# Fifty-two narrow products of zeros behind TensorE's warm-up

## The diff under test

Behind the eight wide products of zeros, 52 more are issued, over 64 columns in place of 512, with the same 128x128 weights of zeros and into the same bank. The wait for the setup's load comes behind them, as it came behind the eight. `KQ1` is of type fp32r.

```diff
+SMALL_ZEROS = 52
...
             pe.wait_ge(s["kq1_zero"], 1)
             for _ in range(WARM_UP):
                 mm(pb[3][:, :], KQ1[:, 0, :], KQ1[:, :, :].rearrange("p r e -> p (r e)"), start=True, stop=True)
+            for _ in range(SMALL_ZEROS):
+                mm(pb[3][:, 0:64], KQ1[:, 0, :], KQ1[:, 0, 0:64], start=True, stop=True)
 
 
             pe.wait_ge(s["setup_in"], 16)
```

## What the kernel has to compute

```python
x = x + _L0_ffn_ref(_L0_cond_ref(x, cond_128, ...), ...)   # convolution along the rows, then W_org and 8 experts' LoRA
x = x + _L1_ffn_ref(_L1_cond_ref(x, cond_128, ...), ...)   # mixing by attended kernels, then 64 gated experts
x = x + _L2_ffn_ref(_L2_cond_ref(x, cond_128, ...), ...)   # convolution, then W and a gated delta
x = x + _L3_ffn_ref(_L3_cond_ref(x, cond_128, ...), ...)   # mixing, then W and 16 scaled adapters
return x
```

```python
ctx = jnp.einsum('nd,od->no', c, c_weight)
out = out + ctx[:, :, None] + bias[None, :, None]
```

## The kernel as it stood

| | |
|---|---|
| time, median of 3 runs | 428.55 us (428.23 to 429.86) |
| the profiled execution's own time | 430.35 us |
| its span | 428.4 us |
| TensorE (PE) busy | 418.1 us, 98% of the span |
| TensorE weight loads (PEld) busy | 317.5 us, 74% |
| VectorE (DVE) busy | 263.2 us, 61% |
| TensorE in the chain that ended last | 90% |

### Its profile

The page is one execution under the profiler, slowest core; times in us unless marked ns, Lnnn a source line. Parts: engine busy times, 40 slices in busy tenths (PEclk is TensorE's granted clock), DMA queues, the critical chain, the costliest instruction groups (busy, mean ns, idle before and its releaser), DMA issues.

```text
span 428.4 us, 9022 instructions
## 1 busy us (share of the span) xinstructions
PE 418.1 (98%) x3636; PEld 317.5 (74%) x3636; DVE 263.2 (61%) x581; ACT 124.2 (29%) x298; POOL 79.6 (19%) x68
## 2 busy tenths in 40 slices
PE   7799999999999999999999999999999999999996
PEld 5487777868777788888888888776766567677785
DVE  3863583137118314768665767585779987777771
ACT  2275320112122015214242252220424333353150
POOL 4036710240060024000100101000000144044040
PEclk9899999999999999999999999999999999999999
DMA  8995350022001000002102015059330000021222
GB/s 272 309 384 138 76 147 2 0 67 81 0 0 50 0 2 26 0 2 75 50 28 98 2 50 172 2 173 293 94 99 2 2 0 2 2 75 51 99 76 98
DMA packets 31732, 33.20 MB, mean 77 GB/s; under 512 B 5814, under 2 KB 22582, under 8 KB 31160
## 3 DMA queue, kind: packets, MB, share of 16 engines
q1 hardware_dynamic: 31280, 32.11, 23.8%
q10 hardware_dynamic: 288, 0.57, 0.4%
q0 software_dynamic: 128, 0.00, 0.0%
HBM read 23.76 MB, written 8.91 MB: 76 GB/s over the span
## 4 chain that ended last, share of the span: by engine, by line
PE 90%; DVE 3%; DMA 2%; ACT 2%; issue 1%; SPq 0%; DVEq 0%; ACTq 0%
PE bank L1182 24%; PE bank L1184 22%; PE bank L1183 22%; PE bank L1193 6%; PE bank L1442 3%; PE bank L1584 2%; PE bank L1462 2%; ACT F L533 2%; PE bank L1206 1%; DVE y_lo L900 1%; PE bank L1529 1%; DMA xf<-scratch_x 1%; PE bank L1471 1%; PE bank L1530 1%; PE bank L1472 1%
## 5 line engine op out<-in xcount | busy, mean ns | idle before, releaser
L1182 PE MATMUL bank<-wa_hi,y_hi 128*128 128x512 f32 x192 | 78.6, 409 | 0.0
L1183 PE MATMUL bank<-wa_lo,y_hi 128*128 128x512 f32 x192 | 75.3, 392 | 0.0
L1184 PE MATMUL bank<-wa_hi,y_lo 128*128 128x512 f32 x192 | 75.2, 391 | 0.0
L1182 PEld LDWEIGHTS bank<-wa_hi,y_hi 128*128 128x128 f32 x192 | 36.2, 189 | 14.9 <-issue 5.1
L1184 PEld LDWEIGHTS bank<-wa_hi,y_lo 128*128 128x128 f32 x192 | 36.2, 189 | 7.9
L1183 PEld LDWEIGHTS bank<-wa_lo,y_hi 128*128 128x128 f32 x192 | 36.4, 190 | 7.0 <-issue 0.2
L630 POOL TENSOR_TENSOR st_lo<-F,st_hi 128x512 fp32r<-128x512 f32 x16 | 20.5, 1291 | 91.3 <-ACT st_hi L416 91.3
L738 DVE TENSOR_TENSOR x<-bank,x 128x512 f32<-128x512 f32 (+1 forms) x48 | 31.9, 676 | 9.1 <-PE bank L1184 9.0
L712 DVE TENSOR_TENSOR F<-bank,ctx_b 128x512 f32<-128x512 f32 x28 | 17.4, 683 | 25.8 <-PE bank L1193 25.8
L754 DVE TENSOR_TENSOR F<-bank,coef 128x512 f32<-128x512 f32 x16 | 10.9, 690 | 35.0 <-PE bank L1184 35.0
L385 ACT ACTIVATE y_hi<-y_all 128x512 fp32r<-128x512 f32 x28 | 15.3, 619 | 53.8 <-DVE y_all L719 53.8
(11 more groups left out here) (202 smaller groups left out, 752.1 us busy)
## 6 DMA issues: line engine op xcount, KB each, us to landing
xf<-in_x SPq DMA_DIRECT2D x16, 256.0 KB, 5.2
x<-in_x SPq DMA_DIRECT2D x4, 1024.0 KB, 18.4
scratch_x<-x SPq DMA_DIRECT2D x16, 256.0 KB, 2.1
xf<-scratch_x SPq DMA_DIRECT2D x16, 256.0 KB, 3.9
out_x<-x SPq DMA_DIRECT2D x16, 256.0 KB, 2.1
x<-in_worg SPq DMA_DIRECT2D x1, 1024.0 KB, 7.6
raw_dn<-in_lora_dn SPq DMA_DIRECT2D x1, 1024.0 KB, 11.6
raw_up<-in_lora_up SPq DMA_DIRECT2D x1, 1024.0 KB, 15.0
```

Of the source, the lines that this page charges most:

```text
L1182: mm(out, lh, rh, start=first, stop=False, skip_group_check=True)
L1183: mm(out, lh, rl, start=False, stop=False, skip_group_check=True)
L1184: return mm(out, ll, rh, start=False, stop=last, skip_group_check=True)
```

## Expected

TensorE, busy 98% of the span, was taken as the bound. The first real product slips about 4.3 us (2.8 at the lower step), part comes back; of a 1 to 4 us loss it took 2.7: 431.2 us, range 428.9 to 434.2.

## Timing with the edit

Change in run time: +1.8%.

The changed kernel took 439.31 us (median of 4 runs, 437.19 to 440.63), beside 429.21 us for the kernel before (median of 4, 428.23 to 430.6). The ratio is 1.0178, with a 95% interval of 1.0115 to 1.0242: slower, by 7.6 us by the ratio and by 10.1 us by the medians.

What follows compares the result with a forecast made beforehand.

Steps and rivals of the forecast that it cites:

- the pause further down: Middle of the second convolution: TensorE stands still for 2.49 us, released by nothing in the profile; taken for late instructions.
- The gap in which TensorE waits for its first operand: Between the wide zeros' end at 5.41 us and the first real product at 6.71: new products fill 1.3 us.
- A step of 0.11 us: In the new block: narrow products start 0.11 us apart, with 64 columns or 8; the columns hardly count.
- the lower price of 0.08 us: In the new block: a step of 0.08 gives 4.2 us for 52 products, first real product held up 2.8.
- 52 products take 5.7 us: In the new block: 52 products take about 5.7 us and hold up the first real product by about 4.3.
- The pause in TensorE is a late block of instructions: Second convolution: 104 more instructions ahead should move the pause that much earlier in the program, before the second convolution.
- The pause ends at about the same time: The 2.49 us pause, though earlier in the program, should end at about the same time as before.
- Some 2.5 us of work is left behind the pause: After the moved pause: an estimate of some 2.5 us of work stands behind it that was ahead of it.
- some 1 us comes back from the clock: Behind the pause: perhaps 1 us comes back from a clock that doesn't fall so long.
- The strongest way named to the other side: Pause and low clock behind it vanish, giving back 2.5 and 1.9 us against 2.8 to 4.3; about 427.5 us.

## Looking back

### Why the prediction was wrong

It forecast 431.2 us, with a range up to 434.2, and 439.31 us was measured. The direction was right, the size was not. The main cause of the loss: the new block keeps TensorE on zeros until 13.20 us, 6.5 us beyond the moment at which its first real product had started before, and the pause further down, which was to take that in, moves back with it. TensorE is 6.5 us late at the first real product, 4.0 at the end of the pause, 6.8 at the first large product, 9.0 at the experts' stage and 9.9 at the end. The run that shows it has the same 52 products with weights 32 columns wide in place of 128: the block then takes 2.71 us in place of 8.22, the first real product starts at 7.92 us, and the kernel takes 432.24 us, 1.0047 times the time before (1.0011 to 1.0083), against 1.0178 (1.0115 to 1.0242) for the change. So it is not the count of instructions, but how long they hold the engine. The loss doesn't grow evenly with that time: blocks of 6.2 and 6.7 us, made of 25 products over 512 columns and of 52 over 256, lost as much as this one of 8.2.

Point by point:

- *The gap in which TensorE waits for its first operand is 1.3 us, and what the block has beyond it is pushed on.* Right for the first real product.
- *A step of 0.11 us, set by the load of 128 columns of weights and hardly by the columns multiplied.* Right at full clock (0.112 us from product to product with 64 columns, 0.128 with 256); the lower price of 0.08 us, for products of one pass, did not come. The Trainium skill, page "TensorE: Matmul & The Clock Gate", section "LDWEIGHTS (loading the stationary operand)", says that the load takes as many ns as it has columns, divided by 1.2, whatever the rows; by that an estimate for 128 columns is 107 ns. The trace agrees for 128 columns at full clock, with its step of 112 ns. For 32 columns the same estimate is 27 ns, and the run showed 52 from product to product, with the 64 columns in it; no run here shows the load of 32 by itself.
- *52 products take 5.7 us.* Missed: 8.22 us. From 8 us on the granted clock was 0.50, that is the lower of the two levels, and the step 0.213 us, though TensorE never stood still. The same number of products over 256 columns kept the clock at 1.00 and took 6.66 us, so narrow products back to back didn't hold the full clock here and wider ones did. The Trainium skill, page "TensorE: Matmul & The Clock Gate", section "What's actually happening", says that the gate follows how busy the array has been; the pair of runs agrees. Yet this miss did not cost the kernel its time: with 256 columns it took 439.98 us, and with 25 products over 512 columns in place of the 52, also at full clock, 440.5 us.
- *The pause in TensorE is a late block of instructions, and 104 more instructions ahead of it move it to an earlier place in the program.* Right as to the place: in every kernel traced, with 0, 12, 25 or 52 products added, the pause fell behind exactly the 222nd pass. The Trainium skill, page "Runtime: NRT & Kernel Launch", section "Instruction fetch mechanics", has instructions arrive in blocks of 16 KiB, or 256 instructions; the page of the profile agrees on the size, with 27 instruction packets of 0.44 MB in all. The same section of the Trainium skill calls the cost of a boundary mostly hidden. Here TensorE stood still for 1.9 to 5.2 us at this one, so the measurement decides. That the pause is a late block stays inferred, from its fixed place in the program and from the packet that comes ahead of its end.
- *The pause ends at about the same time.* This is the step that failed, and the larger of the two terms that make the miss. It ended at 16.85 us before and at 20.87 us after, +4.0 us. It ended at 20.6 to 21.4 us in all five traces whose first real product came at 11.4 us or later, and at 14.6 to 16.9 us in the three where it came by 7.9. In all eight traces the first instruction packet begins 2.4 to 3.2 us ahead of that end: at 13.6 us before, at 11.8 and 12.0 with 12 narrow products and with narrow weights, and at 18.2 to 18.8 in the five late ones. So the block came late in the kernels in which TensorE was late, and a pause that looked like slack for the delay moved along with it.
- *Some 2.5 us of work is left behind the pause.* Right, 2.74 us; and *some 1 us comes back from the clock*: right, 0.86 us. These two make 1.9 us, and the forecast took 2.7 for the whole.
- *Nothing more is lost further down.* This was not written but was in the sum, and it is the second term that failed: from the small tables to the experts' stage the same passes took 14.82 us in place of 11.73, at a mean clock of 0.77 in place of 1.00. Putting the tables' narrow passes one part at a time between large products, with no work added or removed, kept the clock at 1.00 there: 11.83 us in place of 14.81, and 437.42 us in place of 440.9 on the same chip. Another 0.9 us was a longer wait for tiles from memory. The 4.0 us of the pause and these 3.1 and 0.9 us, none of them in the sum, make 8.0 of the 9.9 us that the traced execution lost.

The strongest way named to the other side, a pause that vanishes as TensorE comes late enough, did not happen: even with the first real product 6.5 us later, 2.0 us of it remained.

One gain was left out of the sum. Without the new zeros TensorE stands still for 1.29 us ahead of its first real products, and these and the first convolution then take 4.72 us; with twelve narrow products in that gap they took 3.11 us. The block of 52 forfeits this, as its own half clock lasts into them (5.22 us).

What stays open: why the later half clock came in the changed kernel and not in the traced execution of the kernel before, which has the same narrow passes in the same order. It came in the five traces with 128x128 zeros added and the tables in a row (with 12 zeros too, between 26 and 30 us) and not in that with narrow weights. Nor is it settled what fixes the moment at which the block of instructions arrives: three kernels whose first real product started at 11.4, 11.9 and 13.2 us had the packet begin at 18.2 us all the same. It may wait behind the loads, as the DMA queues were full in all of them (share about 1.0), and no run moved the loads to tell. And that the packet feeds TensorE is inferred from the times, as the profile names no engine for it.

### What to carry to other kernels

Cost a dummy product by what it holds the engine for, which goes by the width of its weights where the columns are few: 0.112 us with 128 columns of weights against 0.052 us with 32, for the same 64 columns multiplied. A filler has to end before the operand that it bridges to; past that it can cost more than its own length (4.7 us late with 25 wide products, some 10 us lost), and a wait later in the program absorbs it only if what ends that wait doesn't itself come later when the engine does, as the block of instructions did here. Where the clock matters, try narrow passes between wide ones and not in a row: here that alone was worth 3 us.

### What the runs showed of the hardware

- The granted clock fell to 0.50 in the middle of narrow products (128x128 weights, 64 columns) that ran with no idle time, at about 8 us in one trace and between 9 and 10 us in two others, and stayed at 1.00 with 256 columns in the same number of products. An engine that shows as busy all the time is no sign that the clock holds.
- For the same reason 52 products over 256 columns were done sooner (6.66 us) than 52 over 64 (8.22 us).
- What looks like a late block of instructions stopped TensorE for 1.85 to 5.21 us while the loads filled the queues (DMA share about 1.0). Where TensorE came to the stop 3.4 us earlier, with the zeros over 256 columns, the stop was 3.2 us longer.
- Behind a gap of 1.29 us the 64 context products took 1.86 us at a granted clock that the profile gives as 1.00, and 1.03 us where zeros filled the gap. A granted clock of 1.00 is no proof of full pace.
